# Ring loads of the feed-forward weights: issued by ScalarE behind its own sign, not by SyncE

**Profile.** How to read it: one execution, slowest core, us unless ns; L and a number is a source line. 1 busy time by engine, 2 the same in 40 slices (tenths; PEclk the granted TensorE clock), 3 DMA queues, 4 the chain that set the end, 5 groups by cost and what they waited for, 6 DMA issues and landing times.

```text
span 1668.1 us, 26658 instructions; the slowest of 8 cores (1662.8 to 1668.1 us)
## 1 busy us (share of the span) xinstructions
PE 1626.0 (97%) x7966; PEld 752.7 (45%) x7978; DVE 955.3 (57%) x1368; ACT 871.6 (52%) x1179; POOL 794.9 (48%) x522
## 2 busy tenths in 40 slices
PE   5999999999999999999999999999999999999997
PEld 2444545544444444444444444444444444444443
DVE  2766666648874674366347446634744663474367
ACT  1366666634446535644653664466366446536633
POOL 2011111110028974865876486577658658753700
PEclk9999999999999999999999999999999999999999
DMA  9688788862347737844963684486368348636714
GB/s 292 191 230 236 227 224 209 207 173 73 115 151 212 217 94 171 238 130 127 252 195 95 192 239 116 127 248 194 99 195 231 119 128 250 200 99 182 227 42 161
DMA packets 80202, 296.49 MB, mean 178 GB/s; under 512 B 9152, under 2 KB 9280, under 8 KB 79168
## 3 DMA queue, kind: packets, MB, share of 16 engines
q1 hardware_dynamic: 77760, 285.35, 60.0%
q0 software_dynamic: 2304, 9.44, 1.8%
HBM read 286.37 MB, written 8.39 MB: 177 GB/s over the span
## 4 chain that ended last, share of the span: by engine, by line
PE 91%; DMA 4%; issue 2%; DVE 1%; ACT 1%; POOL 0%; ACTq 0%; DVEq 0%; SPq 0%; POOLq 0%
PE PS L840 41%; PE PS L927 20%; PE PS L687 14%; PE PS L780 7%; PE PS L920 3%; DMA XS<-xt 2%; PE PS L911 2%; DMA STG<-fu 2%; PE PS L714 1%; DMA STG<-wg 1%; DMA STG<-fg 1%; POOL XS L540 0%; PE PS L791 0%; PE PS L639 0%; PE PS L641 0%
## 5 line engine op out<-in xcount | busy, mean ns | idle before, releaser
L1401 DVE SCALAR_TENSOR_TENSOR X<-PS,RSD,X 128x512 f32<-128x512 f32 x336 | 241.9, 748 | 110.8 <-PE PS L927 104.3
L1717 ACT ACTIVATE A<-STG 128x1024 fp8e4<-128x1024 f32 x252 | 265.7, 1056 | 72.1 <-PE PS L840 34.5
L840 PE MATMUL PS<-XQ,S 128*128 128x512 f16 x992 | 234.3, 379 | 3.0 <-DVE PS L1474 1.8
L840 PE MATMUL PS<-XQ,A 128*128 128x512 f16 x976 | 230.6, 379 | 0.0
L840 PE MATMUL PS<-BT,A 128*128 128x512 f16 x976 | 229.3, 379 | 0.0
L557 POOL TENSOR_TENSOR S<-A,A 128x1024 fp8e4<-128x1024 fp8e4 x61 | 123.2, 2020 | 170.7 <-ACT A L1717 170.6
L564 POOL TENSOR_TENSOR A<-A,A 128x1024 fp8e4<-128x1024 fp8e4 x61 | 122.4, 2007 | 69.1 <-ACT A L1717 69.1
L840 PEld LDWEIGHTS PS<-XQ,S 128*128 128x128 fp8e4 x992 | 96.8, 98 | 120.9 <-issue 4.8
L840 PEld LDWEIGHTS PS<-BT,A 128*128 128x128 fp8e4 x976 | 95.5, 98 | 115.2
L840 PEld LDWEIGHTS PS<-XQ,A 128*128 128x128 fp8e4 x976 | 95.5, 98 | 115.2
L1343 DVE SCALAR_TENSOR_TENSOR P<-PS,P 128x512 f16<-128x512 f32 x128 | 87.1, 690 | 99.3 <-PE PS L840 90.4
(11 more groups left out here) (163 smaller groups left out, 2352.3 us busy)
## 6 DMA issues: line engine op xcount, KB each, us to landing
STG<-fg SPq DMA_DIRECT2D x128, 512.0 KB, 5.2
STG<-fu SPq DMA_DIRECT2D x128, 512.0 KB, 5.7
STG<-fd SPq DMA_DIRECT2D x122, 512.0 KB, 5.7
STG<-wo SPq DMA_DIRECT2D x32, 512.0 KB, 6.4
STG<-wf SPq DMA_DIRECT2D x30, 512.0 KB, 6.4
STG<-wi SPq DMA_DIRECT2D x30, 512.0 KB, 5.4
STG<-wg SPq DMA_DIRECT2D x30, 512.0 KB, 6.8
XS<-xt POOLq DMA_DIRECT2D x16, 576.0 KB, 25.3
```

What stands on the lines that cost most here:

```text
L840: mm = tensor.matmul(bank(into), tile(weights, c), moving[:, :, c, :], start=(first and c == 0), stop=(c == 7), skip_group_check=True)
L1401: return vector.scalar_tensor_tensor(x2_part(t, o), bank(from_bank), RSD[:, t:t + 1], x2_part(t, o), ALU.mult, ALU.add)
L1717: scalar.activation(dst, STG[load % SLOTS][:], AF.Sign, saturate=False).then_inc(s_free, 1)
```

**Starting point.**

| | before |
|---|---|
| device time, median of 3 runs | 1666.43 us (1666.36 to 1667.34) |
| the profiled execution | 1669.6 us; span of its slowest core 1668.1 us (all cores 1662.8 to 1668.1) |
| TensorE, matmuls | busy 1626.0 us, 97% of the span, x7966 |
| VectorE | 955.3 us, 57% |
| ScalarE | 871.6 us, 52% |
| GpSimd | 794.9 us, 48% |
| signs on ScalarE (line 1717) | x378, 265.7 us into A and 126.8 us into WD, 1.06 us each |
| loads of fg, fu, fd issued by SyncE | x128, x128, x122; 5.2 to 5.7 us to landing (median) |
| chain that ended last | 91% TensorE, 4% DMA, 2% issue, 1% ScalarE |
| granted TensorE clock | 0.996 to 0.999 of full speed on every core |

**Reference program.**

```python
# layer 0, D = 2048, H = 8192, x is 1 x 8192 x 2048
i, f, g = x @ Wi.T, x @ Wf.T, x @ Wg.T
a = exp(log_sigmoid(f)); b = silu(i) * (1 - a)
h = linear_scan(a, b)                        # along the sequence
y = rms(h * silu(g)) * w_norm
x = layernorm(x + y @ Wo.T)

xq = activation_quant(rms_norm(x))           # to whole numbers of -128 to 127
p  = silu(xq @ sign(W_g).T) * (xq @ sign(W_u).T)
x  = layernorm(x + p @ sign(W_d).T)
```

**Patch.** From the load of L_A[1, 0] on (366 loads of the ring, all of them behind a sign), SyncE issues none. In `sign`, behind each activation that frees a place, ScalarE waits for s_free to reach that sign's own count and issues the load that takes the place. The order of the loads, the places, the tiles and the counts stay as they are. SyncE's program goes on from the last load of its own to the stores.

```diff
 SLOTS = 4
+
+FROM_SCALAR = L_A[0, 0] + SLOTS
+
+SIGNED = {**{load: ("A", i, part) for (i, part), load in L_A.items()},
+          **{load: ("D", j, h) for (j, h), load in L_WD.items()}}
...
+        def sign_source(load):
+            kind, a, b = SIGNED[load]
+            if kind == "D":
+                return fd[a * 128:(a + 1) * 128, HALF * b:HALF * b + HALF]
+            src = fg if a % 2 == 0 else fu
+            return src[2 * (a // 2 + 1) + b // 2, :, HALF * (b % 2):HALF * (b % 2) + HALF]
...
             def signs(i, part):
-                src = fg if i % 2 == 0 else fu
-                stage(L_A[i, part], src[2 * (i // 2 + 1) + part // 2, :, cols(part % 2)])
-
-            def down(j, h):
-                stage(L_WD[j, h], fd[j * 128:(j + 1) * 128, cols(h)])
+                if L_A[i, part] < FROM_SCALAR:
+                    stage(L_A[i, part], sign_source(L_A[i, part]))
...
             for part in range(4):
                 signs(0, part)
-            for part in range(4):
-                signs(1, part)
-            for i in range(NW):
...
-                            signs(i + 2, part)
-                        for j in DOWN_ORDER[:6]:
-                            down(i + 3 + j, 0)
...
             def sign(load, dst):
                 scalar.wait_ge(w[load % SLOTS], landed(load))
                 scalar.activation(dst, STG[load % SLOTS][:], AF.Sign, saturate=False).then_inc(s_free, 1)
+                coming = load + SLOTS
+                if FROM_SCALAR <= coming < len(STAGED):
+                    scalar.wait_ge(s_free, emptied(load))
+                    scalar.dma_start(out=STG[coming % SLOTS][:],
+                                     in_=sign_source(coming)).then_inc(w[coming % SLOTS], 16)
```

**Effect.** The kernel needs nearly the same time, 0.50% more.

The changed kernel took 1674.75 us (median; 1674.31 to 1675.35) against 1666.39 us (1664.70 to 1667.34): 8.4 us more, ratio 1.0050, 95% interval 1.0038 to 1.0063. The profiled execution took 1674.8 us, with spans of 1667.8 to 1673.2 us, 4.9 us more than before in the mean of the eight cores (1670.2 against 1665.3). In some executions of the later comparisons a die had a lower clock (down to 0.81 of full speed) and took up to 20% longer; the times and ratios leave those executions out, and the mean spans those dies.

A forecast was written before the change was run, and what follows sets the result against it. TensorE was taken to bound the stretch from 560 to 1600 us; ScalarE's added work would lose 0.7 us at each of seven places, 5 us in all: 1666.4 + 5 = about 1671.5 us, between 1666 and 1684 us.

The forecast's parts named there:

- Nothing is won by taking the issue from SyncE: SyncE's removed wait and issue: wins no time, since SyncE issues 0.08 us after the sign ends.
- An added cost of 0.5 us per sign: On ScalarE, behind 366 signs: a wait for their own end and an issue, 0.5 us each, 183 us in all.
- Room on average, none behind the down stages: ScalarE would stand at about 725 of 1040 us; behind each down stage it signs without a pause.
- The chain of a late load, a sign, a seed copy and TensorE: Behind each down stage, four signs add about 2 us; 0.7 us for each of seven places, 5 us.
- Hardly anything in the down stage: Down stage: ScalarE idles 0.96 us before its copy, two signs ahead add 1.0 us; hardly any delay reaches the end.
- The way to no change: ScalarE's issue takes far less than 0.33 us, or congested transfers absorb the delay: 1667 us; within 0.2%, chance 0.33.

**Why the prediction was right, and where it was off.**

The forecast was 1671.5 us with a range of 1666 to 1684, slower with a chance of 0.60; the measured 1674.75 us lies in the range and is slower by 8.4 us (1.0050, 95% 1.0038 to 1.0063), not by 5. Direction and main mechanism were right; the place and the size of the loss were only in part.

The main cause is ScalarE's time. An issue that stands behind a wait for the sign just before it stops ScalarE: 0.08 us to the issue, 0.33 us of issue, 0.16 us until the next instruction starts, and the overlap with the next instruction is gone. From sign to sign it is 1.63 us instead of 0.96. Where ScalarE has the most to do, the copy of a PSUM bank that the product p6 adds to (the seed copy), and at some places GpSimd's weight sums, then come too late for TensorE. The proof is the kernel in which SyncE issued all loads as before and ScalarE spent the time on a wait and a small filler behind each sign: with 1.65 us from sign to sign it took 1.0057 times the kernel before (1.0042 to 1.0072), the changed kernel beside it 1.0047 (1.0034 to 1.0060).

Point by point:

- *Nothing is won by taking the issue from SyncE.* Right. SyncE had issued 0.08 us after the sign's end, and ScalarE also issues 0.08 us after it (sign's end at 790.99, issue at 791.07). The Trainium skill says in "DMA: Bandwidth & Descriptors", section "Issuing engines are not separate DMA queues", that transfers started by any engine run on the same 16 DMA engines, and that starting them on several engines only saves the sequencer's time for the issue. The trace agrees in so far as the mean rate stayed at 178 GB/s before and 177 after; as TensorE bounds both kernels, it tests the rule little.
- *An added cost of 0.5 us per sign.* The mechanism was right and the term too small: 0.67 us (1.63 less 0.96). The sum had the issue, the delay ahead of it and the lost overlap, 0.33 + 0.08 + 0.1, and left out the 0.16 us between the end of the issue and the start of the next instruction.
- *Room on average, none behind the down stages.* Right, and the size of a set says why. A set is seven products of 1.73 us, 12.1 us. The two sets of ScalarE behind a down stage have six signs, the others at most five, but for three sets ahead of the first down stage that have six as well. Besides, each has three copies, and every second one four silu, at about 0.5 us each: 3.5 us with silu, 1.5 without. By this estimate the first set behind a down stage, with silu, makes 9.3 us of work before and 13.3 us after, 1.2 us more than it lasts; the next makes 11.3 us and the third, with five signs and silu, 11.7, so that the 1.2 us are worked off in just these two. p6 comes late three times in a row there, by the distances between TensorE's weight loads. Behind the three early sets p6 lost next to nothing, so the count alone doesn't place the loss. With ScalarE only waiting for each sign's end, it is 11.1 us (6 x 1.26 + 3.5), and that kernel lost nothing; with a short filler behind the wait, 1.55 us from sign to sign, it is 12.8 us, and the mean span of the cores grew by 2.9 us; at the 1.63 us of the changed kernel it grew by 7.9. When SyncE issued the loads of just these three sets behind each down stage, in an otherwise changed kernel, the late p6 from 780 us on were gone, and of the 6.0 us that TensorE's weight loads lose from 480 us on, 3.0 were left.
- *The chain of a late load, a sign, a seed copy and TensorE, with 2 us of delay in the pile and 0.7 us lost at each of seven places.* Here the step was wrong in its picture, and near in its sum. It isn't one long wait behind a transfer that lands late: ScalarE is itself the limit, and the seed copy in the pile comes late whether or not a transfer does. The chain of the forecast does occur, but scattered over cores and places, and in the kernel before as well: there TensorE stood 1.80 us at 1098.89 on core 4, and after the change 2.48 us at 1113.77 on core 5, behind a sign that had waited 2.53 us for its load. TensorE's listed waits for this copy grew only from 1.5 to 2.3 us in the mean of the cores. The loss ahead of p6 is some twenty small stops, most of them 0.05 to 0.5 us net, 3.1 us in all: 0.4 us for each of the seven places, not 0.7. That the forecast total came as near as it did is partly luck, as this term was too large and those of the next point were missing.
- *Hardly anything in the down stage.* Right for the copies inside it, which TensorE still releases. Missed were its entry and p7, a product of gate and up: d2, d6, d7 and p3 lose 1.8 us together, p7 1.2 us. Most of the loss at p7 is ahead of the first down stage, where TensorE waits 0.40 and 0.93 us for GpSimd's weight sum (nothing and 0.37 us before): GpSimd had waited 2.52 us for a sign near 516 us (0.69 before) and then had hardly a pause to make up for it. The prediction had no path through GpSimd. This is why the total is 6.0 us by the weight loads, where seven places of 0.7 us were summed to 5.
- *The way to no change: an issue that takes far less than 0.33 us, or delay that transfers absorb.* The issue took 0.33 us. But the same 366 issues cost next to no ScalarE time when each was put behind the sign after the one it waits for: signs 0.96 us apart again, mean span +1.5 us over before instead of +7.9, in comparisons on two chips. So the price is not that of an issue on ScalarE, but of an issue for which ScalarE must first wait for itself.

What stays open: the median rose by 8.4 us in the first comparison and by 8.6 us in the second, while the weight loads of the one profiled execution of each show 6.0 and 6.5 us; the rest was not traced to a place. The kernel with the filler lost 1.5 us more than the changed one in the mean span; its 0.02 us more from sign to sign may be the cause, which isn't shown.

**What to carry to other kernels.**

Before work goes to an engine that is half idle, count its work per stage against the stage's length, not its share of the span: here 52% busy hid one set of every eight that, with the issues, had 13.3 us of work for 12.1 us, by an estimate from the rows. On an engine that computes, a transfer that waits for the instruction just ahead of it costs the wait, the issue and the restart; leave it to an engine that has nothing else to do, or put it one instruction later, where its condition has long been met. And look for a loss of this kind in the distances of the weight loads: TensorE's listed waits grew by 1.4 us where the weight loads lost 6.0.

**What the runs showed of the hardware.**

A wait of ScalarE for its own last instruction takes the distance of two signs in a row from 0.96 to 1.26 us; with the issue of 0.33 us behind the wait it is 1.63 us. The issue alone, its condition already met, ran within a sign of 1.05 us and left the distance at 0.96 us. "Perfetto Trace Analysis" of the Trainium skill says in "Sequencer Loop" that the sequencer pushes an engine's instructions into a queue, and starts executing control instructions itself. If an issue counts as one of these, it can run beside the engine's work, and the trace agrees (sign at 787.50 for 1.05 us, issue at 787.68 for 0.33 us).

Part of a late product's delay is made up within the product: with the first weight load of a p6 0.35 us late, the other seven closed up by 0.19 us (1.42 us for eight, not 1.61).
